# Two heads in one projection matmul, and the score matmuls laid out to match, in the biased attention of a decoder kernel

**Profile.** How to read it: one execution, slowest core, us unless ns; L and a number is a source line. 1 busy time by engine, 2 the same in 40 slices (tenths; PEclk the granted TensorE clock), 3 DMA queues, 4 the chain that set the end, 5 groups by cost and what they waited for, 6 DMA issues and landing times. The chain is left out here.

```text
span 2044.4 us, 49281 instructions
## 1 busy us (share of the span) xinstructions
PE 1869.8 (91%) x19778; PEld 1372.5 (67%) x19778; DVE 1251.0 (61%) x2923; ACT 882.7 (43%) x1679; POOL 678.2 (33%) x797
## 2 busy tenths in 40 slices
PE   4999999999999999999999999568978999999877
PEld 2566666667888888888656677346656777777643
DVE  5566666637666767665352222258765777777767
ACT  1433333445555555555222223246642444444434
POOL 2111111103333333333215400356602444444446
PEclk8899999999999999999899999779998999999989
DMA  8000000000000000000100112111200000000001
GB/s 287 1 2 0 0 0 0 1 1 1 1 1 0 0 0 0 0 0 1 72 11 24 32 57 98 60 37 22 26 3 2 2 3 2 3 2 2 3 11 31
DMA packets 31366, 40.93 MB, mean 20 GB/s; under 512 B 5225, under 2 KB 25501, under 8 KB 30708
## 3 DMA queue, kind: packets, MB, share of 16 engines
q1 hardware_dynamic: 27124, 31.97, 4.7%
q0 software_dynamic: 4096, 6.83, 1.6%
HBM read 28.30 MB, written 12.06 MB: 20 GB/s over the span
## 5 line engine op out<-in xcount | busy, mean ns | idle before, releaser
L154 POOL TENSOR_TENSOR rstd<-var_eps,minus_half 128x2 f32<-128x2 f32 (+1 forms) x116 | 92.6, 798 | 436.9 <-DVE var_eps L148 397.3
L975 POOL TENSOR_TENSOR xa_probs<-xa_probs,xa_total 128x512 f32<-128x512 f32 x128 | 133.0, 1039 | 196.7 <-DVE xa_total L1041 192.0
L1046 DVE TENSOR_REDUCE xa_top<-ps 128x4 f32<-128x512 f32 x128 | 88.0, 688 | 120.6 <-PE ps L819 119.5
L478 ACT ACTIVATE la_hid<-ps,pack_moe 128x512 f32<-128x512 f32 x128 | 87.7, 687 | 144.4 <-PE ps L310 143.3
L931 ACT ACTIVATE xa_probs<-xa_probs 128x512 f32<-128x512 f32 x128 | 80.7, 631 | 157.5 <-DVE xa_probs L1049 157.4
L2129 PE MATMUL ps<-ba_inT,pack_latent 128*64 128x128 f32 x2048 | 142.2, 284 | 2.8 <-ACT ba_inT L2250 1.4
L808 PEld LDWEIGHTS ps<-xa_kvT,xa_qk_fold 128*128 128x128 f32 x512 | 96.5, 190 | 64.2 <-issue 41.6
L819 PE MATMUL ps<-xa_kvT,xa_qT 128*128 128x128 f32 x1024 | 135.3, 275 | 0.0
L835 PE MATMUL ps<-xa_probsT,xa_kv 128*128 128x512 f32 x256 | 133.3, 602 | 2.1 <-ACT xa_attnT L940 1.8
L310 PE MATMUL ps<-la_h2T,pack_moe 128*128 128x512 f32 x256 | 131.4, 628 | 0.4 <-ACT la_hid L478 0.4
L808 PE MATMUL ps<-xa_kvT,xa_qk_fold 128*128 128x256 f32 x512 | 130.8, 380 | 0.2 <-ACT xa_kvT L898 0.2
(11 more groups left out here) (312 smaller groups left out, 4167.1 us busy)
## 6 DMA issues: line engine op xcount, KB each, us to landing
expert_weights<-experts_dram SPq DMA_DIRECT2D x8, 768.0 KB, 4.5
slot_rows<-zeros SPq DMA_DIRECT2D x1, 2560.0 KB
expert_rows<-slot_rows SPq DMA_DIRECT2D x8, 320.0 KB, 2.9
result_rows<-ex_result SPq DMA_DIRECT2D x8, 320.0 KB, 2.4
pack_moe<-moe_dram SPq DMA_DIRECT2D x1, 2312.0 KB
pack_latent<-latent_dram SPq DMA_DIRECT2D x1, 2050.0 KB, 20.0
pack_latent<-biased_dram SPq DMA_DIRECT2D x1, 2048.0 KB, 7.6
out_dram<-X SPq DMA_DIRECT2D x8, 256.0 KB, 2.3
```

The costliest lines, as they stand in the source:

```text
L154: pool.tensor_tensor(m.rstd[:, 0:tiles], m.var_eps[:, 0:tiles], m.minus_half[:, 0:tiles], ALU.pow).then_inc(sem.rstd, 1)
L478: act.activation(hid[:, n // F0 % 2, n % F0, :], HIDDEN[n % 2], ACT.Silu, bias=w["b1"][:, n:n + 1]).then_inc(hid_ready, 1)
L975: pool.tensor_tensor(probs[:, u % 4], probs[:, u % 4], over(total[:, u % 4], 2, KEYS), ALU.mult).then_inc(probs_ready, 1)
L1046: dve.tensor_reduce(top[:, s % 4], scores, AX.X, ALU.max).then_inc(top_ready, 1)
```

**Starting point.**

| what | value |
|---|---|
| time, median of 3 runs | 2043.36 us (2041.31 to 2046.15) |
| the profiled execution's own time | 2046.15 us |
| its span | 2044.4 us |
| PE busy | 1869.8 us, 91% of the span |
| PEld (weight loads) busy | 1372.5 us, 67% |
| DVE busy | 1251.0 us, 61% |
| ACT busy | 882.7 us, 43% |
| POOL busy | 678.2 us, 33% |
| projections of queries and keys, L2129 | PE 142.2 us in 2048 records |
| scores, L2147 | PE 45.4 us in 2048 records |

**Computes.**

```python
def _L1_xattn_ref(inputs_q, inputs_kv, mask, Wq, Wk, Wv, Wo, rel_bias):
    B, S, E, H, D = (4, 256, 128, 16, 64)
    ...
    q = (inputs_q @ Wq).reshape(batch, q_len, H, D)
    k = (inputs_kv @ Wk).reshape(batch, k_len, H, D)
    v = (inputs_kv @ Wv).reshape(batch, k_len, H, D)
    attention = jnp.einsum('bqhd,bkhd->bhqk', q, k) * (1.0 / jnp.sqrt(D))
    ...
    attention = attention + jnp.take(rel_bias, bucket, axis=1)[None]
    attention = jnp.where(mask, attention, jnp.finfo(jnp.float32).min)
    normalized = jax.nn.softmax(attention, axis=-1)
    output = jnp.einsum('bhqk,bkhd->bqhd', normalized, v).reshape(batch, q_len, H * D)
    return output @ Wo
```

**Modification.** Queries and keys are projected with 128 columns of weights (a pair of heads) against all 256 tokens of the step: two matmuls to a projection in place of eight. Even heads now lie on partitions 0 to 63 and odd ones on 64 to 127, for both sequences. The score matmuls keep their size and number, but pick rows by the parity of the head, as the columns of the array already were. A unit's scores lie in one bank, 0 or 1 by turns, and the TensorE's wait for `masked` is dropped. VectorE's multiplication reads that one bank. The TensorE's steps now run through the same loop helper as those of the other engines.

```diff
@@ -2026,8 +2026,8 @@
         topT = sb("topT", [P, 2, P])
         rows = sb("rows", [P, 2, D])
         inT = sb("inT", [P, 2, NS])
-        qT = sb("qT", [P, 2, H, P])
-        kT = sb("kT", [P, 2, H, P])
+        qT = sb("qT", [P, 2, HP, NS])
+        kT = sb("kT", [P, 2, HP, NS])
         v = sb("v", [P, 2, 2, INNER])
         probs = sb("probs", [P, 4, UH, 2, SEQ])
         probsT = sb("probsT", [P, 2, UH, P])
@@ -2080,7 +2080,7 @@
         def projected(k, n):
 
             if n < 8:
-                return (qT, kT)[n // 4][:, k, 4 * (n % 4):4 * (n % 4) + 4, :].rearrange("p h n -> p (h n)")
+                return (qT, kT)[n // 4][:, k, 2 * (n % 4):2 * (n % 4) + 2, :].rearrange("p h n -> p (h n)")
             return v[:, k, (n - 8) // 2, N * (n % 2):N * (n % 2 + 1)]
 
         def proj_bank(n):
@@ -2122,12 +2122,10 @@
                         pe.wait_ge(in_ready, count(step, 1, 1))
                     copied(pe, step, n - 2)
                     if n < 8:
-                        tokens = inT[:, n // 4, :].rearrange("p (t b q) -> p b t q", t=2, b=2)
-                        for h in range(4):
-                            at = DHX * (4 * (n % 4) + h)
-                            for b in range(2):
-                                mm = pe.matmul(proj_bank(n)[SEQ * b:SEQ * b + SEQ, P * h:P * h + P],
-                                               (w["bq"], w["bk"])[n // 4][:, at:at + DHX], tokens[:, b], start=True, stop=True)
+                        for h in range(2):
+                            hp = 2 * (n % 4) + h
+                            mm = pe.matmul(proj_bank(n)[:, NS * h:NS * h + NS], (w["bq"], w["bk"])[n // 4][:, P * hp:P * hp + P],
+                                           inT[:, n // 4, :], start=True, stop=True)
                     else:
                         t = (n - 8) // 2
                         mm = pe.matmul(proj_bank(n), inT[:, 1, P * t:P * t + P], w["bv1"][:, N * (n % 2):N * (n % 2 + 1)],
@@ -2138,14 +2136,14 @@
 
 
                     t, half = unit(u)
-                    at = slice(SEQ * t, SEQ * t + SEQ)
                     for n in range(UH):
                         for b in range(2):
-                            part = slice(SEQ * b, SEQ * b + SEQ)
                             for par in range(2):
-                                head = 2 * (UH * half + n) + par
-                                mm = pe.matmul(bank(b)[SEQ * par:SEQ * par + SEQ, SEQ * n:SEQ * n + SEQ],
-                                               qT[part, k, head, at], kT[part, k, head, at], start=True, stop=True)
+                                part = slice(DHX * par, DHX * par + DHX)
+                                at = slice(P * t + SEQ * b, P * t + SEQ * b + SEQ)
+                                mm = pe.matmul(bank(u % 2)[SEQ * par:SEQ * par + SEQ, P * n + SEQ * b:P * n + SEQ * b + SEQ],
+                                               qT[part, k, UH * half + n, at], kT[part, k, UH * half + n, at],
+                                               start=True, stop=True)
                     mm.then_inc(scores_done, 1)
 
                 def turn(step, u):
@@ -2218,8 +2216,6 @@
                             top_logits(top)
                         if here and s >= 2 or before and s < 2:
                             turn(step, s - 2)
-                        if here:
-                            reach(pe, masked, count(step, UNITS, s))
                         if ahead >= 1:
                             projection(later(step, 1), PER_SLOT * s + 1)
                         if here:
@@ -2238,8 +2234,7 @@
                 for n in range(PROJ):
                     projection(step_of(0, 0), n)
                 turn_inputs(step_of(0, 1))
-                for n in range(STEPS + 1):
-                    body(step_of(0, n), n % 2, min(2, STEPS - 1 - n))
+                run_steps(pe, STEPS, body, lead=LEAD)
                 turn_top(step_of(0, STEPS - 1))
                 top_logits(step_of(0, STEPS - 1))
 
@@ -2396,9 +2391,8 @@
                         if here:
                             dve.wait_ge(scores_done, count(step, UNITS, s + 1))
                             reach(dve, probs_turned, count(step, UNITS, s - 3))
-                            dve.tensor_tensor(probs[:, s % 4].rearrange("p n b k -> p b n k"),
-                                              m.ps[:, 0:2, 0:UH * SEQ].rearrange("p b (n k) -> p b n k", k=SEQ),
-                                              over(over(scaled_mask[:], 1, UH), 1, 2), ALU.mult).then_inc(masked, 1)
+                            dve.tensor_tensor(by_head(s), bank(s % 2).rearrange("p (h k) -> p h k", k=SEQ),
+                                              over(scaled_mask[:], 1, 2 * UH), ALU.mult).then_inc(masked, 1)
                         if ahead >= 1:
                             copy(later(step, 1), 1 - k, PER_SLOT * s + 2)
                         if s == 0:
```

**After the run.** Change in run time: +0.92%.

The changed kernel takes 2062.39 us (median of 4 runs, 2061.15 to 2064.35) against 2043.26 us: 19 us slower, a ratio of 1.0092 with a 95% interval from 1.0077 to 1.0108. The prediction was 2052 us, slower, with 2066 as the upper end; the direction and the range held, but the loss is twice the 9 us forecast.

A forecast was written before the change was run, and what follows sets the result against it. The prediction took TensorE to bound the biased attention: +26 us for scores less 16 us for fewer shape changes gave +10, taken as +9 us, so 2052 us, with a range of 2038 to 2066 us.

The forecast's parts named there:

- the TensorE bounds the stage: In the biased attention TensorE, busy 98.07 of 100 us at full clock, sets the pace; VectorE has 74.11.
- the price of two-way scores: Scores on only two diagonal blocks: a unit costs about 1.04 us in place of 0.63, 26 us more over 64 units.
- what fewer changes of shape give back: Biased attention on TensorE: 16 weight-shape changes a step instead of 22, 0.16 us each, saving 16 us over 16 steps.
- the dropped wait gives nothing: Dropping TensorE's wait before the scores gives nothing, as scores start right at the end of the projection ahead.
- the loop: Running TensorE's steps through the loop helper was expected to change nothing, as earlier stages loop on TensorE without gaps.
- The sum: Scores +26 us and fewer shape changes -16 us make +10 us; idle time may absorb a little, so +9 us.

**Why the direction was right and the size wrong.**

**The main cause.** The kernel got slower because its score matmuls use two of the four 64x64 blocks of the TensorE's array instead of four. Before, the rows went by sequence and the columns by parity of the head; afterwards both go by parity. A unit of 32 records then takes 1.08 us instead of 0.63, 64 times, on an engine that is 98% busy in this stage. With this one change put into the old kernel, and nothing else, the time rose from 2046.6 to 2069.0 us (ratio 1.0108). With the rows of the score matmuls chosen by sequence again in the changed kernel, together with the old banks and the wait, the time fell to 2037.8 us, 8.9 us under the old kernel (ratio 0.9963). Giving each parity a PSUM bank of its own, with the wait back, left the unit at 1.08 us, so neither the shared bank nor the dropped wait is the reason. The Trainium skill, TensorEngine Tiling (Array Packing), Key Properties, says that different tiles can execute weight loads and matmuls in parallel; the 0.63 us with four blocks in use and 1.08 us with two agree with that.

**Right: the TensorE bounds the stage.** It was busy 98.07 of 100 us before and 98.27 after, at a granted clock of 1.00, the 2.4 GHz level. The steps grew by what its blocks did: 24.75 to 25.83 us.

**Right: the price of two-way scores.** The prediction took it from another stage, where 32 records that use two blocks took 1.08 us, lowered this to 1.04 without a row for it, and put the loss at 0.41 us a unit, 26 us in all. Measured were 1.08 us, which is 0.45 more for most units and 0.35 for the third of each step (slot 2). In time it was 22 us with the narrow projections (the interval of the ratio allows 18 to 26); with the wide ones the two ratios put it at 1.0092 / 0.9963 = 1.013, 26 us.

**Wrong: what fewer changes of shape give back.** This is the step that made the forecast half of the loss. The prediction read the 0.16 us between a narrow projection (1.02 us) and a full-width block of the same columns (0.86 us) as the price of one change of array shape, counted six fewer changes in a step, and took off 1.0 us a step, 16 us. In the changed kernel the blocks other than the scores became 0.72 us a step shorter, 12 us in all; and with four-block scores the kernel with wide projections was only 8.9 us faster than the old one, with steps 0.58 us shorter. The count of changes holds by the program's order (22 and 16); the error is in the price. It isn't one number per change: it depends on which shapes meet, and the changes that stayed became dearer. With full-array matmuls in place of the scores, a wide projection took 0.87 us between its own kind and 0.96 us with a 64x64 block on one side; in the changed kernel it took 1.06 us with such blocks on both. So a wide projection pays about 0.10 us for each side on which a 64x64 block stands, 0.20 us for both, while the narrow one took 1.02 us, 0.16 above 0.86, wherever it stood. Every projection here has at least one such side. Six projections a step got 0.06 us shorter, two got 0.04 us longer, and only transposes (0.15, 0.09 and 0.09 us) and one output projection (0.11 us) gained clearly: 0.7 us together. With four-block scores a little of that was lost again in the scores of slot 2, which took 0.72 and 0.80 us by turns instead of 0.73, and 0.89 in three steps, where the trace shows the next projection waiting for the copies of the keys. The last interval gained nothing either (22.93 us after 22.11), as an output projection in it ran at double length. The Trainium skill, TensorEngine Tiling (Array Packing), Key Properties, says: "Changing tiling mode (not just tile) drains the TensorE". The runs agree that a change costs time, 0.10 us a side for a wide projection here; no run shows that a drain is what takes it.

**Right: the dropped wait gives nothing.** TensorE never waited for `masked` before: in 300 us its only wait was 4.6 us for normalised rows, and 3.8 us afterwards. With the wait put back into the changed kernel, and a bank for each parity, the stage took 424.8 us instead of 425.1.

**Right in the outcome, for a reason that doesn't hold: the loop.** The prediction expected nothing of the loop, as other stages loop without gaps. In the changed kernel that is so: written out again it took 2060.1 us, with an interval that overlaps the looped one's. But put alone into the old kernel the same loop cost 19 us (ratio 1.0088), by four gaps of 3.2 to 3.6 us at its jumps back, each followed by a stretch at a lower granted clock (0.50 over 1.9 us behind one of them, the 1.2 GHz level) that cost 1.2 to 1.4 us more. The wide projections shortened a loop body from 900 to 708 matmul records, and the looped kernel then moved 11 packets of code in 300 us, none of them in the seven steps from 1680 to 1870 us, instead of the 48 of the longer body. That body length decides is read from this pair and the packets; lengths between weren't run. The Trainium skill, Runtime: NRT & Kernel Launch, Instruction fetch mechanics, gives PE room for 2048 instructions, in blocks of 256, and says that a taken branch whose target isn't in the current window of two pages forces a fetch before execution goes on. The four gaps of the long body, with 1800 matmuls and weight loads, agree with it. The short body doesn't: its 1416 are more than two such pages too, and it took its jumps back without a gap and without a packet, so here the code stayed. The page's advice to prefer written-out code isn't borne out by the short body, which lost nothing in the loop that the times show.

**The sum, put right:** by the blocks, the scores cost 1.70 us a step and the others give back 0.72, which is 16 us over 16 steps and not 10. The stage grew by 17.4 us: 12.8 in the twelve steady steps, 2.3 in the last interval and 2.3 in the other steps at its start and end. Of the last interval's 2.3 us, 1.7 are one output projection at a granted clock of 0.53 after idle time. The old kernel with the loop alone has the same long block there (3.76 us), so it doesn't need the new scores. The rest up to 19 us lies outside the stage and within what executions of one kernel differ by (2041.3 to 2046.2 us).

**What to carry to other kernels.**

When operands are laid out anew so that one matmul gets larger, check which blocks of the array the matmuls that read them can still use together: if row and column position follow the same index, only the diagonal is left. Count a change of array shape by the two shapes that meet, from start to next start in the trace, and not by one price for all. Before putting a long body on the TensorE into a loop, look for "issue" gaps at its jumps and for packets on the instruction queue: they tell whether the body is kept or fetched on each turn.

**What the runs showed of the hardware that was not expected.**

- A loop whose body has 900 matmul records (1800 with weight loads) stands 3.2 to 3.6 us at each jump back and fetches code all along (48 packets in 300 us); one with 708 records has no gap and moves no packet in seven steps.
- After such a gap the granted clock falls to the 1.2 GHz level: 0.98 over the 3.6 us of a gap, 0.50 over the 1.9 us behind it. A step with a gap is 4.5 to 4.9 us longer in all, of which 1.2 to 1.4 us are this.
- A block of four 128x256 records costs 0.87 us among blocks of its shape, 0.96 us with a 64x64 block on one side, 1.06 us with one on both. Sixteen records of the narrow shape 128*64 cost 1.02 us next to either.
- Two row blocks that write the same PSUM bank, on different partitions, run as fast as with a bank each (1.08 us both).
